# A two-dimensional recurrent convolution with gated experts: warm-up, new order of the first row pairs, new hand-over, and more banks at the end

### What does this kernel compute?

```python
def _L0_conv_ref(x, w_d, w_u, w_r, w_l):      # x: 16 x 64 x 36 x 100, nine taps
    def conv1d(x, w):
        return jax.lax.conv_general_dilated(x, w, window_strides=(1,), padding=[(PAD, PAD)], dimension_numbers=('NCH', 'OIH', 'NCH'))
    def sweep_fwd(seq, w):
        def step(carry, row):
            new = row + jax.nn.relu(conv1d(carry, w))
            return (new, new)
        _, out = jax.lax.scan(step, seq[0], seq[1:])
        return jnp.concatenate([seq[:1], out], axis=0)
    ...
    rows = jnp.transpose(x, (2, 0, 1, 3))
    rows = sweep_fwd(rows, wd)
    rows = sweep_bwd(rows, wu)
    ...
    cols = sweep_fwd(cols, wr)
    cols = sweep_bwd(cols, wl)
    ...

x = x + _L0_conv_ref(_ln_c(x), L0_conv_w_d, L0_conv_w_u, L0_conv_w_r, L0_conv_w_l)
t = _to_tokens(x)
t = t + _L0_ffn_ref(_ln_t(t), ...)   # 8 experts, the best two of a softmax router
x = _from_tokens(t, x)
```

### What was edited?

It has four parts. TensorE runs eight 128x128 matmuls on constants ahead of the first chunk. In the first row pairs the lists of ScalarE, VectorE and TensorE have another order: the row step of row 3 stands ahead of the last chunk's variance, its products stand in the row steps that use them, and the preparation of the expert weights and of the second sweep's weights on VectorE moves into the row steps of the last pair. At the hand-over from rows to columns the last row is no longer split into two parts, the first column's input is copied straight from where the values lie, per group, and the moves of the last pair follow behind it. In the last region every second group of expert sums uses two other banks.

```diff
         FRONT = 2 * CH
+        WARM = 8
...
+        def sum_banks(r, g):
+            return [LOG, CTB] if r == NR - 1 and g % 2 else SUMS
...
         s_new = [sem(f"s_new{g}") for g in range(G)]
+        s_row0 = sem("s_row0")
+        s_kx = [sem(f"s_kx{g}") for g in range(G)]
...
                             token_means(n, 0)
-                        evict(n - 2, i + 1, 0)
+                        if later(i - 1):
+                            evict(n - 2, i + 1, 0)
                     elif m == 1:
+                        if not later(i - 1):
+                            evict(0, 2, 0)
...
             down_round(1, 0)
+            token_means(0, 0)
             inv_std_front(4)
-            token_means(0, 0)
...
             down_round(1, 1)
+            token_means(1, 1)
+            token_squares(0, 0, 0)
             inv_std_front(5)
-            token_means(1, 1)
             square_front(6)
-            token_squares(0, 0, 0)
             down_round(2, 0)
+            token_squares(1, 0, 1)
             inv_std_front(6)
+            square_front(7)
+            down_round(2, 1)
             token_inverse(0, 0)
-            square_front(7)
-            token_squares(1, 0, 1)
-            down_round(2, 1)
...
+            def cross(j, par, g, q):
+                dst = cols[q * C:(q + 1) * C, j, g].rearrange("p (w a) b -> p w a b", a=2)[:, :, 1 - q]
+                src = new_row[(1 - q) * C:(2 - q) * C, par, q, g].rearrange("p (w b) -> p w b", b=BG)
+                act.activation(dst, src, ACT.Copy).then_inc(s_tra, 1)
...
                     for q in range(2):
...
+                        cross(j, par, g, q)
+            def first_place(g):
+                act.wait_ge(s_new[g], 2 * H - 3)
+                act.activation(kbuf[C:P, g, 0], new_row[0:C, 0, 1, g, 0:BG], ACT.Copy).then_inc(s_kx[g], 1)
...
                     move_cross(HP - 2 - par - 2 * i, par)
-            round_row(2 * H - 3, 0, 1)
-            for g in range(G):
-                act.wait_ge(s_new[g], 2 * H - 2)
-            move_cross(0, 0)
+            act.wait_ge(s_row0, G)
+            cross(0, 0, 0, 0)
+            first_place(0)
+            cross(0, 0, 0, 1)
+            first_place(1)
+            cross(0, 0, 1, 0)
+            cross(0, 0, 1, 1)
...
+            def expert_mean():
+                dve.wait_ge(s_cmean, 1)
+                dve.wait_ge(s_eraw, 6 * 16)
+                nc.vector.tensor_tensor(ew[:, 0:E * C], ew[:, 0:E * C], banks[PREP[0]][:, 0:E * C], ALU.subtract).then_inc(s_em, 1)
+                nc.vector.tensor_tensor(ew[:, E * C:], ew[:, E * C:], banks[PREP[1]][:, 0:E], ALU.subtract).then_inc(s_em, 1)
+            def expert_bias():
+                dve.wait_ge(s_em, 2)
+                nc.vector.scalar_tensor_tensor(ew[:, 0:E * C], eb[:, 0:E * C], 1.0 / C, ew[:, 0:E * C], ALU.mult, ALU.add).then_inc(s_em, 1)
+                nc.vector.memset(cl_w[:, P:], 0.0).then_inc(s_em, 1)
+            def expert_high():
+                dve.wait_ge(s_em, 4)
+                nc.vector.tensor_copy(em[:, 0], ew[:, 0:E * C]).then_inc(s_em, 1)
+                for q in range(2):
+                    half = slice(q * C, (q + 1) * C)
+                    nc.vector.tensor_copy(cl_w[half, P + q * E:P + (q + 1) * E], ew[half, E * C:]).then_inc(s_em, 1)
+                nc.vector.tensor_copy(bias_row, eb[:, E * C:]).then_inc(s_em, 1)
+            def expert_low():
+                dve.wait_ge(s_em, 8)
+                nc.vector.tensor_tensor(em[:, 1], ew[:, 0:E * C], em[:, 0].bitcast(F32), ALU.subtract).then_inc(s_em, 1)
+            last_work = [lambda: low_weights(1), expert_mean, expert_bias, expert_high]
...
                     def between():
-                        if now and m < 2:
+                        if not now:
+                            last_work[m]()
+                        elif m < 2:
                             token_sums(n + m, slot, m, visit)
-                        elif now:
+                        else:
...
                         dve.wait_ge(s_ev, n - 2)
+                    else:
+                        normalise_front(6 + m)
+                        dve.wait_ge(s_xn, 2 + 7 + m)
...
                 down_step(1 + m // G, m % G, first_work[m])
-            normalise_front(6)
-            normalise_front(7)
-            dve.wait_ge(s_xn, 2 + FRONT)
             down_pair(1, 1, 1)
-            low_weights(1)
...
             for g in range(G):
-                down_step(H - 1, g, lambda: None)
+                down_step(H - 1, g, expert_low if g == 0 else lambda: None)
...
+            def same(j, par, g, q):
+                half = slice(q * C, (q + 1) * C)
+                dst = cols[half, j, g].rearrange("p (w a) b -> p w a b", a=2)[:, :, q]
+                src = new_row[half, par, q, g].rearrange("p (w b) -> p w b", b=BG)
+                nc.vector.tensor_copy(dst, src).then_inc(s_trv, 1)
...
                     for q in range(2):
...
+                        same(j, par, g, q)
...
             dve.wait_ge(s_tra, PM * (HP - 2) + 1)
-            up_step(2 * H - 3, 1, 0, 1)
             for g in range(G):
-                nc.vector.tensor_copy(new_row[:, 0, 0, g], rows[:, 0, g]).then_inc(s_new[g], 1)
-            for g in range(G):
-                dve.wait_ge(s_new[g], 2 * H - 2)
-            move_same(0, 0)
-            dve.wait_ge(s_tra, PM * HP + 1)
-            dve.wait_ge(s_trv, G + PM * HP)
-            for g in range(G):
-                nc.vector.tensor_copy(kbuf[:, g], cols[:, :, g, 0]).then_inc(s_k[g], 1)
+                nc.vector.tensor_copy(new_row[:, 0, 0, g], rows[:, 0, g]).then_inc(s_row0, 1)
+            def last_row(g):
+                dve.wait_ge(s_mm[g], 2 * H - 3)
+                nc.vector.scalar_tensor_tensor(new_row[:, 0, 1, g], banks[CONV[g]][:, 0:NV], 0.0, rows[:, 1, g],
+                                               ALU.max, ALU.add).then_inc(s_new[g], 1)
+            def first_column(g):
+                nc.vector.tensor_copy(kbuf[:, g, 1:HP], cols[:, 1:HP, g, 0])
+                nc.vector.tensor_copy(kbuf[0:C, g, 0], new_row[0:C, 0, 0, g, 0:BG]).then_inc(s_k[g], 1)
+            last_row(0)
+            dve.wait_ge(s_row0, G)
+            dve.wait_ge(s_tra, PM * (HP - 1) + 1)
+            dve.wait_ge(s_trv, G + PM * (HP - 1))
+            first_column(0)
+            first_column(1)
+            same(0, 0, 0, 0)
+            dve.wait_ge(s_new[0], 2 * H - 3)
+            same(0, 0, 0, 1)
+            last_row(1)
+            dve.wait_ge(s_new[1], 2 * H - 3)
+            same(0, 0, 1, 0)
+            same(0, 0, 1, 1)
...
                     dve.wait_ge(s_cb[g], u)
+                    if isinstance(u, int) and u == 1:
+                        dve.wait_ge(s_tra, PM * (HP - 1) + 1 + 2 * (g + 1))
+                        dve.wait_ge(s_trv, G + PM * (HP - 1) + 2 * (g + 1))
...
-            with dve.Fori(1, W) as u:
+            col_step(1, 1)
+            with dve.Fori(2, W) as u:
...
                 dst = tokens_of(r, lo, hi).rearrange("p (t r n) -> p r t n", r=2, n=C)
-                src = twin[SUMS[0] // 2][:, :, 0:(hi - lo) * C].rearrange("p r (t n) -> p r t n", n=C)
+                src = twin[sum_banks(r, g)[0] // 2][:, :, 0:(hi - lo) * C].rearrange("p r (t n) -> p r t n", n=C)
...
                     row_step(2 * i + 1 + m // G, 0, m % G)
-                    if m % G == 0:
+                    if m == 0 and not later(i - 1):
+                        variance_front(7)
+                    elif m == 1 and not later(i - 1):
+                        pe.wait_ge(s_ln, FRONT)
+                        turn(0, 1 - slot, 0)
+                    elif m % G == 0:
+                        if not later(i - 1):
+                            pe.wait_ge(s_xn, 2 + FRONT)
...
+            pe.wait_ge(s_cst, 4)
+            for k in range(WARM):
+                mm(banks[CONV[0]][:, 0:P], mean_w[:, :], mean_w[:, :], start=True, stop=True)
...
             center_front(7)
-            variance_front(7)
-            pe.wait_ge(s_xn, 2 + FRONT)
...
                     pe.wait_ge(s_k[g], u)
+                    if isinstance(u, int) and u == 1:
+                        pe.wait_ge(s_kx[g], 1)
...
             pe.wait_ge(s_wcol, 2 * 16)
-            with pe.Fori(1, W) as u:
+            col_step(1, 0)
+            with pe.Fori(2, W) as u:
...
                 if p == lo:
-                    pe.wait_ge(s_o, group_no(r) + g + 2)
+                    pe.wait_ge(s_o, group_no(r) + g + (1 if r == NR - 1 and g > 0 else 2))
+                    if r == NR - 1 and g == 1:
+                        pe.wait_ge(s_tl, back_no(NR))
...
                         half = slice(h * C, (h + 1) * C)
-                        last = mm(banks[SUMS[h]][:, col:col + C], stage(r, p)[half, e], ident[half, half],
+                        last = mm(banks[sum_banks(r, g)[h]][:, col:col + C], stage(r, p)[half, e], ident[half, half],
```

(7 more changed lines are left out.)

### What does the profiler show before the change?

How to read it: one execution, slowest core, us unless ns; L and a number is a source line. 1 busy time by engine, 2 the same in 40 slices (tenths; PEclk the granted TensorE clock), 3 DMA queues, 4 the chain that set the end, 5 groups by cost and what they waited for, 6 DMA issues and landing times.

```text
span 1278.5 us, 30756 instructions
## 1 busy us (share of the span) xinstructions
PE 1253.2 (98%) x10991; PEld 1152.0 (90%) x10991; DVE 746.1 (58%) x1614; ACT 532.3 (42%) x1433; POOL 531.5 (42%) x654
## 2 busy tenths in 40 slices
PE   7999999999999899999999999999999999999997
PEld 5999999999999899999999999999777777777775
DVE  5666666455555322222222222243999999999997
ACT  6455555344444322222210000130666767676763
POOL 1354554000000000000014444454788888888886
PEclk9999999999999899999999999999999999999999
DMA  4122222000000000000001222111002010101011
GB/s 163 54 68 66 73 75 85 1 0 0 0 0 0 1 0 0 0 0 0 0 16 53 69 69 69 47 60 35 2 8 99 28 53 28 53 28 53 28 54 53
DMA packets 15835, 47.60 MB, mean 37 GB/s; under 512 B 2960, under 2 KB 3472, under 8 KB 15760
## 3 DMA queue, kind: packets, MB, share of 16 engines
q1 hardware_dynamic: 15616, 46.28, 10.7%
q10 hardware_dynamic: 144, 0.33, 0.1%
HBM read 31.86 MB, written 14.75 MB: 36 GB/s over the span
## 4 chain that ended last, share of the span: by engine, by line
PE 96%; DVE 2%; ACT 1%; issue 1%; DMA 0%; DVEq 0%; ACTq 0%
PE twin L1179 36%; PE twin L1053 29%; PE twin L1217 13%; PE twin L1234 7%; PE twin L1154 5%; PE twin L1170 3%; PE twin L1092 2%; PE twin L1073 0%; DVE scratch L998 0%; DVE act_buf L1006 0%; PE twin L1080 0%; DMA x_in<-x 0%; DVE spare L998 0%; DVE tnum L784 0%; ACT spare L697 0%
## 5 line engine op out<-in xcount | busy, mean ns | idle before, releaser
L1179 PE MATMUL twin<-kbuf,late 128*128 128x136 f32 (+2 forms) x3940 | 459.6, 280 | 5.0 <-DVE kbuf L899 5.0
L1179 PEld LDWEIGHTS twin<-kbuf,late 128*128 128x128 f32 x3940 | 458.5, 192 | 5.3 <-DVE kbuf L899 5.3
L1053 PE MATMUL twin<-parts 128*128 128x384 f32 (+2 forms) x2070 | 380.6, 343 | 3.7 <-DVE act_buf L770 2.2
L1053 PEld LDWEIGHTS twin<-parts 128*128 128x128 f32 x2070 | 368.2, 189 | 7.1 <-DVE act_buf L770 2.9
L962 DVE SCALAR_TENSOR_TENSOR kbuf<-twin,act_buf 128x144 f32<-128x144 f32 x394 | 121.3, 308 | 333.4 <-PE twin L1179 333.4
L422 POOL TENSOR_TENSOR act_buf<-kbuf,x_in 128x144 f32 (+1 forms) x140 | 68.5, 490 | 523.6 <-DVE kbuf L962 523.6
L1217 PE MATMUL twin<-em,parts 64*128 64x512 f32 x1350 | 213.8, 421 | 1.4 <-ACT spare L697 0.9
L645 ACT ACTIVATE act_buf<-kbuf 128x144 f32 x196 | 63.2, 323 | 166.8 <-DVE kbuf L962 166.8
L1217 PEld LDWEIGHTS twin<-em,parts 64*128 64x128 f32 x1350 | 112.0, 187 | 22.4 <-issue 8.3
L660 ACT ACTIVATE squares<-twin 128x384 f32<-128x384 f32 (+1 forms) x81 | 37.9, 468 | 209.8 <-PE twin L1154 208.0
L797 DVE SCALAR_TENSOR_TENSOR act_buf<-twin,act_buf 128x400 f32 (+1 forms) x70 | 40.2, 575 | 75.3 <-PE twin L1053 51.9
(11 more groups left out here) (123 smaller groups left out, 1571.0 us busy)
## 6 DMA issues: line engine op xcount, KB each, us to landing
x_in<-x_col SPq DMA_DIRECT2D x20, 720.0 KB, 4.1
result<-act_buf SPq DMA_DIRECT2D x34, 400.0 KB, 3.0
scratch<-x_tok SPq DMA_DIRECT2D x8, 448.0 KB, 3.3
spare<-x_tok SPq DMA_DIRECT2D x8, 448.0 KB, 3.4
scratch<-x_tok SPq DMA_DIRECT2D x8, 384.0 KB, 3.1
spare<-x_tok SPq DMA_DIRECT2D x8, 384.0 KB, 3.1
x_in<-x SPq DMA_DIRECT2D x3, 400.0 KB, 5.1
x_in<-x SPq DMA_DIRECT2D x2, 200.0 KB, 4.0
```

The lines of the kernel that those rows point to most:

```text
L1053: last = mm(acc[:, lo:hi], vw[:, k, wpart, si], carry[:, cpart, g, lo + s * BG:hi + s * BG], start=first and si == 0, stop=final and si == ...
L1179: last = mm(banks[CONV[g]][:, lo * BG:hi * BG], hw[:, k, si], kbuf[:, g, lo + s:hi + s].rearrange("p j b -> p (j b)"), start=si == 0, stop ...
```

### What were the times without the change?

| | |
|---|---|
| time, median of 3 runs | 1282.1 us (1280.45 to 1282.62) |
| time of the profiled execution | 1280.34 us |
| its span in the profile | 1278.5 us |
| TensorE busy | 1253.2 us (98%) |
| VectorE busy | 746.1 us (58%) |
| ScalarE busy | 532.3 us (42%) |
| GpSimd busy | 531.5 us (42%) |
| share of TensorE in the chain that ended last | 96% |

### Faster or slower?

New time over old: 0.9872, so faster.

The changed kernel takes 1264.84 us (median of four runs, 1264.45 to 1265.12), and the kernel before, measured beside it, 1281.38 us (1280.45 to 1282.62): a ratio of 0.9872, with a 95% interval of 0.9858 to 0.9886. The profiled execution took 1265.12 us, with a span of 1263.3 us against 1278.5.

What follows compares the result with a forecast made beforehand. The prediction took TensorE to bound the kernel, with 96% of the chain of waits; gains of 6.9 us (first rows), 6.8 (hand-over) and 0.3 (end) sum to 14.0, giving 1268.1 us, range 1265.5 to 1271.5.

Steps and rivals of the forecast that it cites:

- the clock as a price beside the wait: Behind TensorE's gaps: row 3's step takes 4.45 us against 2.94, and 26 column matmuls take 5.50 against 2.97.
- The 14.0 us: Whole kernel: the forecast gain, 6.9 us at the first rows, 6.8 at rows to columns, 0.3 in the last region.
- the first term: First row pairs, warm-up and weight preparation: closing TensorE's gaps there gains 7.3 us together, of which 6.9 were counted.
- The hand-over: From rows to columns: group 0's first column starts right after group 1's last row step, gaining 4.97 + 2.5 - 0.7 = 6.8 us.
- The 2.5 us of clock: First column steps: 26 matmuls take 5.50 us, against 2.97 at a granted clock of 1.00.
- the 0.7 us kept back: Rows to columns: about 0.7 us subtracted from the gain for group 1's last row and its copies.
- The end: Ahead of tile 10's expert sums: the 0.75 us wait for the previous addition is partly behind GpSimd; gain about 0.3 us.
- The other side: First and last row pairs: misfit orders stall six row steps and lower their clock, 22 us lost, 1290 us; chance of slower 0.02.

### Why was the prediction right in kind and too small in size?

The main cause of the outcome is that TensorE, which carried 96% of the chain of waits, lost its idle stretches in the first row pairs and at the hand-over from rows to columns, and with them the lower clock behind two of them: before, the granted clock was 0.61 in row 3's step and 0.50 in the first column steps, and it is 1.00 in both in the changed kernel. Behind the third, the 1.45 us ahead of row 6, the step took 2.94 us, no longer than elsewhere. The hand-over alone, put into the kernel before, took 7.35 us off (1273.53 us); the new order of the first row pairs and the moved weight preparation alone took 8.24 us off (1272.64 us). The warm-up taken out of the changed kernel cost 1.07 us between the medians, of which the traces show 0.40 at the first row step, where 0.7 were forecast; another 0.39 lie in the last expert sums, which ran at a lower clock in that run. Together that is 16.0 to 16.7 us, beside 16.5 measured between the medians.

**Right: the mechanism and the places.** That row 3 needs only row 2's carry, and that the last chunk's variance can fill in behind it, was forecast, and the changed kernel's trace shows it: row 3's step starts right behind the centring, with no idle time, and takes 3.14 us where it took 4.45. That the preparation of the weights on VectorE would hide in the last row pair was right: the lead of 8.07 us after row 6's steps is still 8.07 us at the end of the rows. Put back behind the second pair it restores an idle time of 1.44 us and costs 1.7 us between the traces, 2.1 between the medians.

**Right: the clock as a price beside the wait.** About 2.5 us at the hand-over and 1.51 at row 3 were put down to the lower clock. With matmuls on constants in the gaps and every wait left as it was, the kernel before fell from 1280.47 to 1275.76 us, and row 3's step from 4.45 to 2.94 us. So some 4.7 us of the gain are clock, and the rest, over 11 us, is idle time. The Trainium skill's page "TensorE: Matmul & The Clock Gate" says in its section "What's actually happening" that the array's clock is held at half until activity releases it; the trace agrees, with a granted clock of 0.50 in the first column steps after the gap, and 1.00 there when the gap was filled.

**Wrong: the base of the sum.** This step failed: the mechanism was right, and the size was not. The 14.0 us were read from one execution, which took 1280.34 us, and were taken off a median of 1282.1 us, 1.76 us above it. Both are fair numbers of the same kernel, but its times differ with the mean granted clock: of nine executions of the kernel before, the six at 0.996 took 1279.75 to 1281.22 us, and the three at 0.994 took 1281.34 to 1282.31. The clock comes back sooner or later after the same gap: 4.97 us of idle time at the hand-over cost 2.2 us of clock in the trace of before and 1.4 in that of the new order alone, and the first row step came 6.37 to 7.10 us after the first chunk's first matmul in traces without the warm-up, 5.49 to 5.61 with it. The change takes the gaps away, and the longer stretches with them; its times lie between 1264.45 and 1265.12 us. Taken off the profiled execution, as the rows were, the same terms give 1280.34 - 14.0 = 1266.3 us, inside the range of 1265.5 to 1271.5. The Trainium skill's page "TensorE: Matmul & The Clock Gate" has, in the same section, that the number of matmuls at the lower clock at a kernel's start changes from run to run; the traces here agree, with the 6.37 to 7.10 us at the start, and show it behind the gap at the hand-over too, with the 2.2 and 1.4 us.

With matmuls on constants at the start, around the last chunk's variance and at the hand-over, the spread of 2.6 us (1279.75 to 1282.31) fell to 0.58, so most of it belongs to these places. Two things stay open. No trace of an execution at 0.994 is on hand, so where its extra time lies is inferred and not read. And with the hand-over's gap alone filled, ten executions at one and the same mean clock, 0.998, still spread over 2.4 us, so the recorded mean does not tell the whole.

**Wrong: the first term, 6.9 us, measured 8.07.** Some 0.4 us of the 7.3 added up were left out of it with no reason given, and they came in full. The other 0.76 us lie in how the rows were read. The sum took idle times and one step's length, 1.42 + 2.23 + 1.51 + 1.45 + 0.7 = 7.31 us. But idle time counts from the modelled end of the matmul before, and the listed length of a centring or a variance is not what it costs in a full stream: in the changed kernel a variance at 25.31 us, listed with 0.83, has the centring 0.67 us behind it (25.98). Before, the last centring was listed with 0.83 us ahead of its gap, and the variance, alone between two gaps, with 0.94; in the stream they cost 0.67 each, which gives back 0.16 + 0.27 us. Closing the gap ahead of row 6 gave 1.71 us and not the 1.45 listed: the lead is 6.36 us at the matmul on the expert weights (46.09 against 39.73 us) and 8.07 at the turn behind row 6's steps. That is another 0.26 us, and 0.07 are left. So each gap closed gave back some overlap at its edges as well.

**Nearly right: hand-over and end.** The hand-over was forecast at 6.8 us and measured 7.00 between the traces, which is closer than its parts. The 2.5 us of clock measured 2.2: from group 1's last row addition to the third column addition it took 11.03 us before, and 8.81 with the gap filled. And of the 0.7 us kept back for group 1's last row and its copies only 0.38 were spent: that row's addition comes 7.69 us earlier (414.11 against 421.80 us), where the lead had been 8.07. The two errors offset each other, and that is luck. The end was forecast at 0.3 us and gave 0.15: with the other banks the sums of tile 10 no longer wait for VectorE's addition, but GpSimd's sums come no sooner, and the wait is 0.77 us instead of 0.75. This part was not run alone, so the 0.15 us rest on two traces.

In all the time came 3.26 us below the forecast of 1268.1: 1.76 from the base (1282.1 - 1280.34), 1.17 + 0.20 - 0.15 from the terms, and 0.28 because the profiled execution of the changed kernel lies that much above its median.

**The other side, 1290 us by new stalls in the row steps,** did not come: no row step of the first or the last pair has an idle time in front of it.

### What carries over to other kernels?

Take a sum of rows off the time of the execution that the rows come from, and look first whether the kernel's times differ with the mean granted clock; a change that closes TensorE's gaps takes that difference away as well. A gap of TensorE is worth its idle time, plus the overlap that the pipeline loses at its edge, plus what the matmuls behind it lose where the clock falls, and matmuls on constants put into the gap measure that last part by itself. Where a wait can't be removed, filling it gives back that part: here 4.7 us, with nothing else changed but two waits that the added matmuls need.

### What did the runs show that was not expected?

The granted clock of the first microseconds can't be read from the windows: the kernel before shows 1.00 between 4.80 and 7.80 us, though the four passes there took 3.00 us, and two such passes follow each other every 0.67 us later on.

```profile
4.80:7.80 3.00, 3.00 (x5) 1.63 (x6) 0.83 (x1) 1.24 (x2) 0.00 (x0) 1.00 1.03 407
```

The warm-up is not free either. Its sixteen passes take 3.78 us and end about when the first chunk has landed; the chunk's first matmul starts at 5.04 us with it, and at 4.51 to 4.95 us in the traces without it. The first four passes take 2.11 us with it, and not the 1.3 of the full rate. Whether fewer matmuls would do more was not tried.

The lower clock can come at the end too. Without the warm-up, the last sixteen expert sums of the profiled execution took 1.05 us at a granted clock of 0.51, where the changed kernel's took 0.66 at 1.00. So half of the 0.81 us between these two profiled executions has its place there, and not at the start.
